# A weight sum placed earlier on GpSimd, and ten small loads moved from SyncE to ScalarE

### What does this kernel compute?

```python
# cross attention, 16 heads of 32, keys = values = context
x = x + (softmax(q @ k.T * scale) @ v) @ W_out.T + b_out            # q from layernorm(x)
# self attention
ct_q  = xn @ Wd_q_w + Wd_q_b                                        # 512 -> 256
query = (ct_q @ Wu_q_w + Wu_q_b) + rope(ct_q @ Wq_r_w + Wq_r_b)     # 256 -> 512
ct_kv = xn @ Wd_kv_w + Wd_kv_b
key   = (ct_kv @ Wu_k_w + Wu_k_b) + rope(xn @ Wk_r_w + Wk_r_b)
value = ct_kv @ Wu_v_w + Wu_v_b
x = x + (softmax(query @ key.T / s) @ value) @ Wo_w + Wo_b
# experts: argmax of the gate picks one
x = x + W2[e] @ gelu(W1[e] @ xn + b1[e]) + b2[e]
```

### What does the change do?

`SUM_AT` goes from 10 to 0, so that GpSimd meets the sum of the two weights, and its wait for their loads, ten steps earlier in its program: ahead of `keep_last(0, ...)` and `move_last(1, ...)`. `load_small` is issued by ScalarE and no longer by SyncE, at the same step 18; in ScalarE's program it stands behind the exponentials and the move of the probabilities of that step and earlier ones, and ahead of the cut of xout part 1. Buffers, sizes and semaphores stay.

```diff
-SUM_AT = 10
+SUM_AT = 0
...
     def sync_program():
-        def broadcast(dst, name):
-            src = ins[name]
-            sp.dma_start(dst, src.unsqueeze(0).broadcast_to([P, src.shape[0]])).then_inc(small_loaded, 16)
-
-        def load_small():
-            broadcast(bias_xout[:, :], "L0_xattn_b_out")
...
-            if step == BIAS_LOAD_AT:
-                load_small()
...
     def scalar_program():
+        def broadcast(dst, name):
+            src = ins[name]
+            act.dma_start(dst, src.unsqueeze(0).broadcast_to([P, src.shape[0]])).then_inc(small_loaded, 16)
...
+        def load_small():
+            broadcast(bias_xout[:, :], "L0_xattn_b_out")
+            broadcast(bias_g[:, :], "L0_ffn_bg")
+            act.dma_start(out_bias[:, :], ins["L0_attn_Wo_b"].rearrange("(g p) -> p g", p=P),
+                          allow_slow_non_contiguous=True).then_inc(small_loaded, 16)
+            act.dma_start(wg[:, :, :], ins["L0_ffn_Wg"].rearrange("(g p) e -> p g e", p=P)).then_inc(small_loaded, 16)
+            broadcast(bias_qk[:, 0, :], "L0_attn_Wq_r_b")
+            broadcast(row_uq[:, :], "L0_attn_Wu_q_b")
+            broadcast(bias_qk[:, 1, :], "L0_attn_Wk_r_b")
+            broadcast(row_uk[:, :], "L0_attn_Wu_k_b")
+            broadcast(bias_v[:, 0:D], "L0_attn_Wu_v_b")
+            broadcast(bias_out[:, :], "L0_attn_Wo_b")
...
+            if step == BIAS_LOAD_AT:
+                load_small()
```

### What did one profiled run look like?

How to read it: one execution, slowest core, us unless ns; L and a number is a source line. 1 busy time by engine, 2 the same in 40 slices (tenths; PEclk the granted TensorE clock), 3 DMA queues, 4 the chain that set the end, 5 groups by cost and what they waited for, 6 DMA issues and landing times. The chain is left out here.

```text
span 786.3 us, 26326 instructions
## 1 busy us (share of the span) xinstructions
PE 710.5 (90%) x10502; PEld 552.1 (70%) x10502; DVE 580.8 (74%) x1184; ACT 433.5 (55%) x1085; POOL 337.5 (43%) x687
## 2 busy tenths in 40 slices
PE   5899889898998988989989889899886879999997
PEld 4556767787786877877878778687775656666664
DVE  4566576887978868879788797885547657788883
ACT  3453375666665756567666666574323545555552
POOL 1122263444534425444344354442405256866642
PEclk9998899999999999999999999999998999999999
DMA  8993575666575575764765647650602996644430
GB/s 276 295 228 72 122 165 120 175 152 185 133 170 165 146 163 148 163 176 125 172 185 149 171 136 172 168 131 21 241 28 67 375 391 248 186 161 135 148 97 4
DMA packets 114377, 129.07 MB, mean 164 GB/s; under 512 B 14478, under 2 KB 81294, under 8 KB 114256
## 3 DMA queue, kind: packets, MB, share of 16 engines
q1 hardware_dynamic: 108192, 111.12, 52.3%
q0 software_dynamic: 5520, 16.26, 6.0%
q10 hardware_dynamic: 544, 0.00, 0.0%
HBM read 114.77 MB, written 14.42 MB: 164 GB/s over the span
## 5 line engine op out<-in xcount | busy, mean ns | idle before, releaser
L899 ACT ACTIVATE prob<-scores,negmax 128x257 f32<-128x257 f32 x256 | 118.2, 475 | 93.4 <-DVE negmax L1099 92.0
L559 PE MATMUL stage_banks<-qkv_hi,operand_hi 128*128 128x398 f32 x256 | 98.4, 384 | 8.4 <-DVE operand_lo L1103 6.9
L1089 DVE STREAM_TRANSPOSE k_t<-keys 128x512 f32<-128x512 f32 x128 | 84.2, 687 | 29.0 <-DMA keys<-in_ctx 29.0
L1099 DVE TENSOR_REDUCE negmax<-scores 128x2 f32<-128x514 f32 x128 | 82.0, 681 | 9.4 <-PE scores L610 9.2
L560 PE MATMUL stage_banks<-qkv_lo,operand_hi 128*128 128x398 f32 x256 | 88.6, 346 | 0.0
L561 PE MATMUL stage_banks<-qkv_hi,operand_lo 128*128 128x398 f32 x256 | 88.4, 345 | 0.0
L1651 PE MATMUL stage_banks<-w_all,hidden 128*128 x184 | 82.8, 592 | 0.6 <-ACT hidden L1704 0.6
L1747 DVE TENSOR_TENSOR w_lo<-w_all,w_hi 128x512 fp32r<-128x512 f32 x89 | 76.1, 913 | 0.2
L1354 POOL COPY plast<-prob 128x2 f32<-128x2 f32 x128 | 24.2, 189 | 120.4 <-ACT prob L899 119.0
L620 PE MATMUL scores<-consts,prob 128*128 128x128 f32 x512 | 74.9, 275 | 1.0 <-ACT prob L899 1.0
L634 PEld LDWEIGHTS att_bank<-prob_t,context 128*32 128x32 f32 x4096 | 45.4, 112 | 41.3 <-issue 38.5
(11 more groups left out here) (260 smaller groups left out, 1679.4 us busy)
## 6 DMA issues: line engine op xcount, KB each, us to landing
keys<-in_ctx SPq DMA_DIRECT2D x256, 128.0 KB, 4.4
context<-in_ctx SPq DMA_DIRECT2D x64, 512.0 KB, 4.5
w_all<-in_L_ffn_W SPq DMA_DIRECT2D x16, 1024.0 KB, 13.2
b<-in_L_ffn_b SPq DMA_DIRECT2D x23, 256.0 KB, 3.9
norm_scratch<-norm SPq DMA_DIRECT2D x16, 256.0 KB, 3.8
x_tile<-in_x SPq DMA_DIRECT2D x8, 256.0 KB
x_pair<-in_x SPq DMA_DIRECT2D x8, 256.0 KB, 3.0
x_scratch<-x_tile SPq DMA_DIRECT2D x8, 256.0 KB, 2.6
```

Of the source, the lines that this page charges most:

```text
L559: pe.matmul(to, op_hi[op][:, c, :], w_hi[name][:, c, columns], start=(c == 0), stop=False)
L899: act.activation(prob[pair][:, gg, :], scores[:, g, 0:J], ACT.Exp, bias=negmax[b % 2][:, g:g + 1], accum_out=sums[t % 2][:, g, bl:bl + 1]) ...
L1089: dve.transpose(dst, src).then_inc(keys_turned, 1)
L1099: dve.tensor_reduce(negmax[b % 2][:, 2 * pair:2 * pair + 2], scores[:, 2 * pair:2 * pair + 2, 0:J], AX.X, ALU.max, negate=True).then_inc(m ...
```

### How fast was the old version?

| | |
|---|---|
| median of 3 runs | 790.0 us (788.11 to 790.66) |
| the profiled execution, its time and span | 788.11 us, span 786.3 us |
| TensorE matmul busy | 710.5 us (90%) |
| VectorE busy | 580.8 us (74%) |
| ScalarE busy | 433.5 us (55%) |
| GpSimd busy | 337.5 us (43%) |
| TensorE busy, 20 to 30 us, 30 to 40 us, 40 to 50 us | 8.73, 8.75, 10.00 us |
| ScalarE busy, the same three stretches | 4.33, 4.85, 4.41 us |

### What did the forecast say?

TensorE, in order and 90% busy, was taken as the bound, with setup delays reaching the end unless gaps absorb them. 790.0 + 2.5 (sum) + 3 (issues) - 0.5 (absorbed) = 795.0 us, range 790.5 to 800.5 us.

### What happened to the run time?

The kernel now needs 1.2% more time.

The changed kernel takes 799.9 us (797.97 to 800.77, 4 runs) against 789.73 us before: ratio 1.0117, with a 95% interval from 1.0084 to 1.0151. By the ratio it is slower by 9.2 us, by the medians by 10.2 us. The profiled execution took 795.62 us (span 793.8 us), the kernel before 788.11 us (span 786.3 us).

A forecast was written before the change was run, and what follows sets the result against it.

The forecast's parts named there:

- The order on GpSimd: GpSimd's sum at step 0 goes ahead of the copy completing batch 1's keys; TensorE's scores and sum products start 2.5 us later.
- The block on ScalarE: Ten issues at 0.45 to 0.8 us between ScalarE's xout cuts, 4.5 to 8 us without cutting; plus 3 us for TensorE.
- the 2.67 us before 38.31 us: Idle ScalarE time near the xout cuts, said to give back some of the 4.5 to 8 us of issues.
- 0.5 us of absorption: Later gaps on TensorE were to absorb about 0.5 us of the slip.
- SyncE's relief: Ten issues leave SyncE, one of which took 3.58 us; its earlier loads bring nothing that TensorE waits for.

### Why the direction was right and the size was half

**Main cause, as measured.** Two gaps opened on TensorE in the first 50 us of setup, 3.97 and 4.54 us long: one because GpSimd's copy of the last context row for batch 1's scores now stood behind the sum, one because ten DMA issues stood ahead of ScalarE's cuts. The work behind each gap began at half the clock, which added another 3.2 us. The kernel took 799.9 us against 789.73. The ten loads issued by ScalarE in one block made it 1.0080 times the time before when moved alone (6.3 us), the sum at step 0 1.0031 times (2.4 us, interval from none to 5.4 us), both 1.0117 times. Within their intervals the parts add up: 0.0080 + 0.0031 = 0.0111.

**The order on GpSimd: right.** It was forecast that the sum can't start earlier because it waits for its weights, and that the small copy for batch 1's keys, now behind it, holds TensorE's scores. The sum still started when its load landed (19.52 us, 18.89 before), the copy ran at 22.33 us in place of 12.84, and the scores waited for it. Forecast for the products that use the sum (the q products) was plus 2.5 us; they came 3.1 us later, 2.2 us with the sum moved alone.

**The block on ScalarE: mechanism right, term too small.** It was forecast that ten DMA issues in a row on ScalarE would delay its cuts of the weights, which free the PSUM banks for the first k unit. Forecast was 4.5 to 8 us of issues; they took 6.6 us (36.52 to 43.08 us). The effect on TensorE was put at 3 us, since ScalarE's idle time nearby would give some back, and the 2.67 us before 38.31 us were named for it. But that idle time lies behind the first k unit (35.60 us in the kernel before) and ends on its result, so it could give back nothing ahead of it. Ahead of it ScalarE stood idle for only 1.4 us between its cuts (0.88, 0.28 and 0.28). Of the 6.6 us of issues 4.2 reached TensorE, which waited 4.54 us for a bank. With the same ten loads issued by ScalarE one at a step, the wait for a bank was gone and the ratio 0.9992.

**The clock: the term that was missing.** The forecast's sum held only waits, and everything behind a gap was taken at its old duration. After the gaps of 3.97 and 4.54 us the granted clock was 0.50 (of full speed) until about 27 and 48 us, and the q products took 8.70 us in place of 7.11 and the first k unit 3.59 us in place of 1.96, together 3.2 us. With unused products in both gaps, which leave the waits and take away the idleness, these took 7.13 and 1.98 us and the ratio was 1.0060, although the first filler held the scores 0.8 us too long.

**The sum with measured terms.** 3.1 (order on GpSimd, of which 0.6 is the load's spread) + 1.6 (clock) + 4.2 (block) + 1.6 (clock) - 1.1 (a pause given back) = 9.4 us at the k products behind batch 2's scores (49.15 us against 39.72), and by the ratio the kernel is 9.2 us slower. The forecast had 2.5 + 3 - 0.5 = 5.0 us; its 0.5 us of absorption came from no row. That 799.9 us still lies in the stated range, 0.6 us below its upper end, is in part luck: no bound of it was worked out from the clock.

**SyncE's relief brings nothing: right.** SyncE's timeline in the changed kernel:

```profile
28.93 3.67 SPq L458 DMA_DIRECT2D keys<-in_ctx  x4
39.73 0.38 SPq L469 DMA_DIRECT2D soft_block<-in_L_attn_Wo_w  x1
49.28 0.33 SPq L451 DMA_DIRECT2D context<-in_ctx  x1
```

It was forecast that SyncE, rid of the ten issues, would start later loads earlier and that TensorE would gain nothing from it. SyncE is free from 32.6 us on and then waits for what TensorE has not done yet; its next context load is issued at 49.28 us, where it was 42.44 us before. With the ten loads issued one at a step by ScalarE and the sum left where it was, SyncE did get ahead (the load of `Wo` at 35.44 us in place of 41.63, the next context load at 40.43 in place of 42.44), and the ratio was 0.9992 all the same. The Trainium skill, "DMA: Bandwidth & Descriptors", Issuing engines are not separate DMA queues, says that issuing from several engines saves only the sequencer's time to issue. The traces agree: that time was 9.8 us on SyncE, where nobody waited for it, and it became 6.6 us on ScalarE, where TensorE did.

What stays open: why one issue in each block takes 1.4 to 2.0 us and the others 0.35 to 0.73 us, and how much of the moved sum's slip reaches the end: the stretch from the statistics of tile 1 to the next ones, in which the clock is low for a while in every kernel, took from 33.8 us (sum alone) to 37.4 us (before) in the seven traces. Nor was the copy for batch 1's keys tried ahead of the moved sum; in the kernel before it ran at 12.84 us, 6 us before the sum could start.

### What carries over to other kernels?

When a wait for a load is moved ahead in an in-order program, look at what stands behind it: the early wait gives the sum nothing if its input lands at the same time, and holds everything after it. Move DMA issues to a compute engine one by one into its gaps, not in a block in front of work that frees buffers, and look at where the last of them is first used. Count idle time as a reserve only if it lies ahead of the instruction that waits. When a forecast opens a gap of some us on TensorE, add to it the work after the gap at the half clock, which here was another 1.6 us for each gap of about 4 us, and 1.1 us for one of 2.66.

### What was not expected of the hardware?

- With the sum moved alone, a wait of 2.66 us before the scores was followed by a clock of 0.50; the wait of 1.27 us before the q products in the kernel before was not (1.00 in every stretch read from 18 to 28 us).
- The same ten issues took 9.8 us on SyncE, right behind four loads of keys of 128 KB each (one issue, of a 16 KB load, took 3.58 us), 6.6 us in a block on ScalarE, and 3.9 us in all when spread over ten steps (0.33 to 0.46 us each).
- A DMA issue on ScalarE does not wait for the activation in front of it to end: issue at 34.58 us, activation from 34.57 to 35.17 us.
- A float32 product of 128x256 took 0.46 us at full clock and is recorded as two instructions.
